# Gelu's half in banks of its own, table loads ahead, loads in three groups, and a new order of the queues

### What does this kernel compute?

```python
h = _layernorm(x) * (1 + ca) + sa
x = x + ga * attn(h)        # 16 heads of 8, twice: all tokens; tokens of the same nearest prototype
h = _layernorm(x) * (1 + cb) + sb
x = x + gb * ffn(h)
...
def _layer(x, wqkv, qs, ksc, wo, lg, lb, w1, b1, w2, b2):
    q, k, v = jnp.split(shift_token(x) @ wqkv, 3, axis=-1)      # 8 heads of 64
    q, k = rotary_xpos(l2norm(q) * qs, l2norm(k) * ksc)
    x = x + local_attention(q, k, v) @ wo                       # windows of 64, one look back
    h = layernorm(shift_token(x)) * lg + lb
    a, g = jnp.split(h @ w1 + b1, 2, axis=-1)                   # 341 each
    return x + (a * jax.nn.gelu(g, approximate=False)) @ w2 + b2
```

### What does the change do?

The hidden products of a layer become two operations, `gg` (Gelu's half, first) and `ga` (the other half), with two banks each where three banks held both. ScalarE's table loads are written into the queue's order by hand, ahead of the waits of the first operation that needs them. The inverse root of the first norm moves from ScalarE (and three VectorE steps) to a power on GpSimd. `f_h` and the choice of the segment are written with other operands. The transposed local probabilities lose 64 columns, and so does the first product on them. The loads come in three groups, and the rotary tables, the layers' biases and the scaling of their weights are worked out behind operations of batch 0. The planner's durations are new, it counts table loads and changes of TensorE's tile size, and all keys in `WHEN` are new.

```diff
-        op("ga", *v, on="pe", us=2.76, lag=0.2, after=[("f_h", b, 1 + l)],
-           opens=[("bank", "GA", *v, t) for t in range(HCH)] + [("gat", "GAT", *v), ("gel", "GELS", *v)], closes=[("HF", b, 1 + l)])
-        op("ga_gelu", *v, on="act", us=3.7, after=[("ga", *v)])
+        op("gg", *v, on="pe", us=1.38, lag=0.2, after=[("f_h", b, 1 + l)], opens=[("bank", "GG", *v, i) for i in range(2)],
+           closes=[("HF", b, 1 + l)])
+        op("ga", *v, on="pe", us=1.38, lag=0.2, after=[("f_h", b, 1 + l)], opens=[("bank", "GA", *v, i) for i in range(2)],
+           closes=[("HF", b, 1 + l)])
+        op("ga_gelu", *v, on="act", us=1.12, after=[("gg", *v)], opens=[("gel", "GELS", *v)], closes=[("GG", *v, i) for i in range(2)])
         for t in range(HCH):
-            op("ga_gate", *v, t, on="dve", us=0.395, after=[("ga_gelu", *v)] + ([("ga_gate", *v, t - 1)] if t else []), closes=[("GA", *v, t), *([("GELS", *v)] if t == HCH - 1 else [])])
+            op("ga_gate", *v, t, on="dve", us=0.395, after=[("ga_gelu", *v), ("ga", *v)] + ([("ga_gate", *v, t - 1)] if t else []),
+               opens=[] if t else [("gat", "GAT", *v)], closes=[[], [("GA", *v, 0)], [("GA", *v, 1), ("GELS", *v)]][t])
...
-        op("rstd", b, on="act", us=0.4, after=[("stats", b), ("norm", b - 1)])
+        op("xrstd", b, on="pool", us=1.1, after=[("stats", b), ("norm", b - 1)])
...
+            if on == "pe" and TILES.get(n[0]) != tile:
+                start = max(start, free[on] + DRAIN_US)
+            if on == "act" and TABLES.get(n[0], tables) != tables:
+                start = max(start, free[on] + TABLE_US)
...
+        if on == "pe":
+            us, first_us = PRODUCT_US[n[0]]
+            us = CLOCK * (us + (first_us if TILES.get(n[0]) != tile or start > free[on] + 0.03 else 0))
+            tile = TILES.get(n[0])
+        elif on == "act":
+            tables = TABLES.get(n[0], tables)
...
-PERIOD_US = 115.2741
+PERIOD_US = 87.2397
...
-    "ga": {(0,): 465.45, (1,): 538.9},
...
+    "gg": {(0,): 359.877, (1,): 408.827},
+    "ga": {(0,): 360.017, (1,): 409.386},
...
+                if n[0] in ahead:
+                    ahead.pop(n[0])()
...
-            for dst, src in ((wqk[:], w_qk), (wv[:], w_v), (pro[:], protos), (wo[:], w_o), (wf[:], w_f), (col[:], cols),
-                             (con[:, 0:c], consts[:, 0:c]), (rotary, consts[:, c:e]), (con[:, c:c + NT * NSEG], consts[:, e:CONST_W]),
-                             (qsc, qk_scale), (fqkv[:], w_qkv), (fwo[:], w_out), (fw1[:], w_1),
-                             (fw2[:], w_2), (ct, c_t), (wmod, w_mod)):
-                sp.dma_start(dst, src).then_inc(w_loaded, 16)
-
-            sp.wait_ge(set_dve, 5)
-            for m in range(2):
-                r = 64 * m + ROW_MAX
-                sp.dma_start(KA[r:r + 2, :, :], onesb[:, :].unsqueeze(1).broadcast_to([2, PAIRS, S])).then_inc(ones_loaded, 16)
+            for dst, src in ((ct, c_t), (wmod, w_mod), (con[:, 0:c], consts[:, 0:c]), (con[:, c:c + NT * NSEG], consts[:, e:CONST_W]),
+                             (col[:], cols), (wqk[:], w_qk), (pro[:], protos), (wo[:], w_o), (wf[:], w_f), (wv[:], w_v)):
+                sp.dma_start(dst, src).then_inc(first_loaded, 16)
+
+            def later_loads():
+                for dst, src in ((rotary, consts[:, c:e]), (qsc, qk_scale)):
+                    sp.dma_start(dst, src).then_inc(rope_loaded, 16)
+                sp.wait_ge(set_dve, 6)
+                for m in range(2):
+                    r = 64 * m + ROW_MAX
+                    sp.dma_start(KA[r:r + 2, :, :], onesb[:, :].unsqueeze(1).broadcast_to([2, PAIRS, S])).then_inc(ones_loaded, 16)
+                for dst, src in ((fqkv[:], w_qkv), (fwo[:], w_out), (fw1[:], w_1), (fw2[:], w_2)):
+                    sp.dma_start(dst, src).then_inc(layers_loaded, 16)
...
+                {"scatter": later_loads})
...
+            def xrstd(b):
+                settle("xrstd", b)
+                pool.wait_ge(*done("stats", b))
+                if b >= 1:
+                    pool.wait_ge(*done("norm", b - 1))
+                pool.tensor_scalar(xve[:], xmv[:, :, 1], LN_EPS, None, ALU.add).then_inc(pow_step, 1)
+                pool.wait_ge(pow_step, POWS[("xrstd", b)])
+                pool.tensor_tensor(xrs[:], xve[:], minus_half[:, :].broadcast_to([P, NT]), ALU.pow).then_inc(end("xrstd", b), 1)
...
-            def rstd(b):
-                act.wait_ge(*done("stats", b))
-                if b >= 1:
-                    act.wait_ge(*done("norm", b - 1))
-                act.activation(xln[:], xmv[:, :, 1], ACT.Ln, bias=bias[:, 0:1]).then_inc(rstd_step, 1)
-                act.wait_ge(rstd_step, b + 1)
-                act.activation(xrs[:], xln[:], ACT.Exp, scale=-0.5).then_inc(end("rstd", b), 1)
...
-                act.activation(PTs[:, slot("PTS", b, l, h)], bank("LT", b, l, h)[:, 0:3 * P], ACT.Copy).then_inc(end("lt_copy", b, l, h), 1)
+                act.activation(PTs[:, slot("PTS", b, l, h)], bank("LT", b, l, h)[:, 0:2 * P + WIN], ACT.Copy).then_inc(end("lt_copy", b, l, h), 1)
...
-                act.wait_ge(*done("ga", b, l))
-                last = turn_of("ga_gelu", b, l)
-                if last:
-                    for t in range(HCH):
-                        act.wait_ge(*done("ga_gate", *GELUS[last - 1], t))
+                for sm, n in freed("GELS", b, l):
+                    act.wait_ge(sm, n)
+                act.wait_ge(*done("gg", b, l))
                 for t in range(HCH):
                     m = HSZ[t]
-                    ins = act.activation(gel[0:m, t, :], bank("GA", b, l, t)[0:m, 0:S], ACT.Gelu, bias=cv(f"b1g{l}{t}")[0:m, :])
+                    ins = act.activation(gel[0:m, slot("GELS", b, l), t, :], bank("GG", b, l, t // 2)[0:m, S * (t % 2):S * (t % 2) + S],
+                                         ACT.Gelu, bias=cv(f"b1g{l}{t}")[0:m, :])
                 ins.then_inc(end("ga_gelu", b, l), 1)
-                act.preload_act_table_set(EXP_TABLES)
...
+            def table(name):
+                return "gelu_and_others" if name == "ga_gelu" else EXP_TABLES if name in ("st_exp", "f_rstd", "rnorm", "ls_exp") else None
...
+            loaded = EXP_TABLES
+            ahead = {"turn_copy": lambda: act.wait_ge(rope_set, 8), "ga_gelu": lambda: act.wait_ge(late_step, 14)}
+            for _, n in PLAN:
+                if n[0] in ahead:
+                    ahead.pop(n[0])()
+                if n[0] in steps:
+                    if table(n[0]) not in (None, loaded):
+                        loaded = table(n[0])
+                        act.preload_act_table_set(loaded)
+                    steps[n[0]](*n[1:])
...
-                dve.tensor_tensor(xr2[:], xrs[:], xrs[:], ALU.mult).then_inc(norm_step, 1)
-                dve.wait_ge(norm_step, 3 * b + 1)
-                dve.scalar_tensor_tensor(out=xr2[:], in0=xmv[:, :, 1], scalar=LN_EPS, in1=xr2[:], op0=ALU.add, op1=ALU.mult)\
-                    .then_inc(norm_step, 1)
-                dve.wait_ge(norm_step, 3 * b + 2)
-                dve.scalar_tensor_tensor(out=xr2[:], in0=xr2[:], scalar=-3.0, in1=xrs[:], op0=ALU.add, op1=ALU.mult)\
-                    .then_inc(norm_step, 1)
-                dve.wait_ge(norm_step, 3 * b + 3)
+                dve.wait_ge(*done("xrstd", b))
                 for t in range(NT):
-                    ins = dve.tensor_scalar(xn[:, t, :], xt[:, b % 2, t, :], xmv[:, t, 0:1], xr2[:, t:t + 1], ALU.subtract, ALU.mult)
+                    ins = dve.tensor_scalar(xn[:, t, :], xt[:, b % 2, t, :], xmv[:, t, 0:1], xrs[:, t:t + 1], ALU.subtract, ALU.mult)
...
-                dve.tensor_tensor(leq[:], lg, lmax[:].unsqueeze(2).broadcast_to([P, NT, NSEG]), ALU.is_ge).then_inc(hot_step, 1)
-                dve.wait_ge(hot_step, 4 * b + 2)
-                dve.tensor_tensor(lwt[:], leq[:], rev, ALU.mult).then_inc(hot_step, 1)
+                for t in range(NT):
+                    dve.scalar_tensor_tensor(out=lwt[:, t, :], in0=lg[:, t, :], scalar=lmax[:, t:t + 1], in1=rev[:, t, :],
+                                             op0=ALU.is_ge, op1=ALU.mult).then_inc(hot_step, 1)
...
+            def set_rope():
+                dve.wait_ge(rope_loaded, 16 * N_ROPE)
+                for l in range(LAYERS):
+                    for k in range(4):
+                        dve.scalar_tensor_tensor(out=rope[:, l, k], in0=rotary[:, P * k:P * k + P].rearrange("p (t d) -> p t d", t=NT),
+                                                 scalar=-1.0 if k < 2 else 1.0, in1=qsc[:, l, k, :].unsqueeze(1).broadcast_to([P, NT, FD]),
+                                                 op0=ALU.mult, op1=ALU.mult).then_inc(rope_set, 1)
+
+            def fold_layers():
+                dve.wait_ge(*done("fus", 0))
+                dve.wait_ge(late_full, 1)
+                fo = bank("FUS", 0)[:, S:2 * S]
+                for l in range(LAYERS):
+                    for t in range(HCH):
+                        m = HSZ[t]
```

(125 more changed lines are left out.)

305 lines of the change are left out of this document (127 added, 178 removed), and 18 rows, old and new, of the table WHEN.

### Where does the old version spend its time?

One profiled execution on the slowest core, in us unless ns is written; L12 is line 12 of the kernel. 1 busy time (PEld: TensorE's weight loads), 2 busy tenths in 40 slices (PEclk: granted clock), 3 DMA queues, 4 the chain that ended last, 5 costly groups with the idle time before them and its releaser, 6 DMA issues.

```text
span 3182.6 us, 62699 instructions
## 1 busy us (share of the span) xinstructions
PE 2648.7 (83%) x19213; PEld 1539.7 (48%) x19213; DVE 2218.5 (70%) x6133; ACT 2256.2 (71%) x5571; POOL 1118.6 (35%) x2060
## 2 busy tenths in 40 slices
PE   2688888888888888888888888888888888888876
PEld 2354455444445445545545445544445545445543
DVE  3566677777778877667777667876667776667753
ACT  0477777777777777777777777777777777777773
POOL 1133333343334334333333333433333333333331
PEclk7799999999999999999999999999999999999997
DMA  3111000111100011110011110011110011100000
GB/s 101 35 34 36 26 27 21 36 36 36 33 28 27 23 36 37 36 31 27 20 32 36 36 31 27 20 31 37 36 31 28 18 34 36 36 30 23 20 3 2
DMA packets 97415, 98.29 MB, mean 31 GB/s; under 512 B 7428, under 2 KB 83652, under 8 KB 96964
## 3 DMA queue, kind: packets, MB, share of 16 engines
q1 hardware_dynamic: 97092, 94.29, 9.5%
HBM read 59.62 MB, written 29.36 MB: 28 GB/s over the span
## 4 chain that ended last, share of the span: by engine, by line
PE 42%; ACT 21%; DVE 18%; issue 13%; POOL 2%; DMA 1%; SPq 1%; DVEq 0%; ACTq 0%; POOLq 0%
PE banks L1387 4%; PE banks L1420 4%; PE banks L1436 4%; PE banks L1447 3%; PE banks L1470 3%; ACT PT L823 3%; PE banks L1459 3%; PE banks L1299 3%; PE banks L1332 3%; PE banks L1410 3%; PE banks L1319 3%; DVE negm L1050 2%; PE banks L1412 2%; DVE rot L1144 2%; ACT gel L903 2%
## 5 line engine op out<-in xcount | busy, mean ns | idle before, releaser
L729 POOL TENSOR_SCALAR Pr<-Pr,rsum 128x128 f32<-128x128 f32 (+1 forms) x1024 | 395.3, 402 | 1073.8 <-DVE rsum L1175 1073.1
L1050 DVE TENSOR_REDUCE negm<-banks 128x4 f32<-128x1024 f32 x512 | 620.3, 1218 | 54.7 <-PE banks L1299 51.8
L823 ACT ACTIVATE PT<-banks 128x1024 f32<-128x1024 f32 x512 | 513.7, 1027 | 155.5 <-PE banks L1319 154.3
L761 POOL TENSOR_TENSOR rot<-qs,rope 128x256 f32<-128x256 f32 x512 | 390.9, 797 | 136.5 <-ACT qs L854 133.8
L1387 PE MATMUL banks<-fqkv,sh 128*128 128x512 f32 x768 | 377.8, 615 | 13.6 <-DVE rot L1144 8.8
L879 ACT ACTIVATE Pr<-Sm,nmx 128x128 f32<-128x128 f32 x512 | 203.8, 398 | 246.7 <-DVE nmx L1169 240.5
L1420 PE MATMUL banks<-con,Pr 128*128 128x128 f32 x1536 | 275.8, 289 | 40.3 <-POOL Pr L729 33.3
L748 POOL COPY sh<-yT 64x256 f32<-64x256 f32 x128 | 50.2, 393 | 731.2 <-DVE yT L1196 404.5
L1332 PE MATMUL banks<-PT,vaug 128*32 128x256 f32 x4096 | 288.7, 401 | 7.7 <-ACT PT L823 6.7
L1299 PE MATMUL banks<-KA,QA 56*128 56x256 bf16 x2048 | 214.7, 292 | 91.2 <-DMA KA<-scratch 28.4
L1319 PE MATMUL banks<-QA,KA 58*128 58x256 bf16 x2048 | 201.2, 282 | 88.4 <-ACT PT L823 62.4
(11 more groups left out here) (181 smaller groups left out, 5407.1 us busy)
## 6 DMA issues: line engine op xcount, KB each, us to landing
scratch<-parts SPq DMA_DIRECT2D x64, 384.0 KB, 2.8
QA<-scratch SPq DMA_DIRECT2D x128, 96.0 KB
KA<-scratch SPq DMA_DIRECT2D x128, 96.0 KB
QA<-scratch SPq DMA_DIRECT2D x128, 64.0 KB
KA<-scratch SPq DMA_DIRECT2D x128, 64.0 KB
xt<-x_dram SPq DMA_DIRECT2D x32, 128.0 KB, 2.8
QA<-scratch SPq DMA_DIRECT2D x128, 32.0 KB
KA<-scratch SPq DMA_DIRECT2D x128, 32.0 KB
```

What stands on the lines that cost most here:

```text
L729: ins = pool.tensor_scalar(v, v, rsum[:, s, t:t + 1], 1.0, ALU.mult, ALU.mult)
L761: ins = pool.tensor_tensor(r[:, :, hf * z:hf * z + hf], q[:, :, hf * (1 - z):hf * (1 - z) + hf], sn[:, :, hf * z:hf * z + hf].broadcast_to ...
L823: act.activation(PT[:, slot("P", b, p)], pair("ST", b, p), ACT.Exp).then_inc(end("st_exp", b, p), 1)
L1050: dve.tensor_reduce(negm[:, :, :, p], pair("S", b, p), AX.X, ALU.max, negate=True).then_inc(end("s_max", b, p), 1)
```

### How long did it take before?

| | |
|---|---|
| median of 3 runs | 3179.76 us (3176.21 to 3193.84) |
| profiled execution, its time / its span | 3184.37 / 3182.6 us |
| TensorE busy | 2648.7 us, 83% |
| ScalarE busy | 2256.2 us, 71% |
| VectorE busy | 2218.5 us, 70% |
| GpSimd busy | 1118.6 us, 35% |
| mean granted TensorE clock | 0.94 |
| chain that ended last | PE 42%, ACT 21%, DVE 18%, issue 13% |

### What was expected?

No engine is full; a chain of waits hopping between engines through fixed queue orders sets the end, one batch every 95.5 us. Sum: 3180 - 10 - 32 x (2.7 + 1.0 + 1.5) = 3004 us, range 2905 to 3115.

### What happened to the run time?

The edit saved 6.2% of the run time.

The changed kernel takes 2985.84 us (median of 3 runs, 2985.48 to 2988.76) against 3179.76 us, a ratio of 0.938 (95% interval 0.934 to 0.943): 194 us or 6.1% less. The forecast was 3004 us, range 2905 to 3115.

What follows compares the result with a forecast made beforehand.

Steps and rivals of the forecast that it cites:

- The start: Loads and set-up before batch 0: first load group and later folds start it some 15 us sooner, 10 us kept.
- Gelu and its table: Gelu, twice a batch: half the hidden products' wait and a table load off the chain, up to 5.4 us, 2.7 counted.
- Narrower tiles and lighter queues: Narrower transposes and products, rsqrt on GpSimd and fewer VectorE steps in each batch: 1 us a batch counted.
- The new order: Re-ordered engine queues, against TensorE's idle share of about 13 us a batch: 1.5 us a batch, the least certain term.
- The 82 us of TensorE time a batch taken as a floor: TensorE's busy time in each batch: 32 x 82 plus fill leaves no less than about 2740 us.
- The way to the other side: Gelu's tile takes four banks, score bank pairs come free later: 1 us more a batch, 3202 us; slower 0.08.

### Why was the prediction right, and which of its steps were not?

The time (3004 us forecast, 2986 measured) and the direction were right, and so was the main idea, that no engine is full and the waits between them set the pace. But the terms of the sum were off both ways and one of the largest was missing, so that the sum came within 18 us is in part luck. The main cause of the 194 us is in the new code and not in the new order: with the new code kept in the old order the kernel took 2998.8 us, with the old code in the new order 3312.5 us. By the trace it has two parts beside an earlier start of 12 us: a batch in which TensorE's clock does not fall takes 88.0 us for 91.7 (about 115 us in all), and the clock falls in far fewer batches (about 70 us).

- **The start**, forecast 15 us earlier and 10 us kept. The first transpose came 17.5 us earlier (18.68 for 36.22 us) and batch 0 ended 12.4 us earlier (253.6 for 266.0 us). The size is right, the reason for the 5 us taken back is not: it was put down to the later loads, but with the same loads and the old order batch 0 ended at 248.3 us, 17.7 us earlier. The 5 us went to the new order.
- **Gelu and its table**, forecast 2.7 us a batch, as half of 2 x (1.4 us for half of the hidden products + 1.3 us for a table load that follows the wait). Making Gelu wait for both halves again in the changed kernel cost 32 us, 1.0 us a batch (89.0 for 88.0 us where the clock does not fall). The table's part rested on a wrong reading: before the change the load already stood ahead of the wait (it ran from 1502.95 us, and Gelu followed at 1504.51 with 0.27 us idle). Moving only the return load in the kernel before changed 3163 to 3184 us, a ratio of 1.008. A load takes 1283 ns in the traces, and there are four a batch before and after. The Trainium skill, "ScalarE: Activation LUTs", section "What ACT_TABLE_LOAD costs", gives about 1283 ns for a load and adds about 1380 ns of drain for every switch. The traces agree with the load and show no such drain at these switches: the load starts 0.01 us behind Gelu's end (1505.72 us) and the exponential 0.01 us behind the load's (1507.01), and the measurement decides.
- **Narrower tiles and lighter queues**, forecast 1 us a batch. Putting the 64 dropped columns of the transposed probabilities back cost 21 us (0.7 us a batch), putting the old forms of the small steps back 43 us (1.4 us): 2.0 us together, twice the forecast. The forecast priced ScalarE's and TensorE's rows and gave VectorE's steps no price of their own.
- **The new order**, forecast 1.5 us a batch. Beside the new code it is worth 13 us in all: 0.6 us a batch, less the 5 us at the start. Where the clock does not fall it saves 0.9 us a batch (88.0 for 88.9), but 7 of 29 batches are again lengthened by over 1.5 us by a fall, where none was. Beside the old code it costs 4.2%.
- **The clock was not in the sum.** TensorE's clock fell to 0.50 twice a batch in the kernel before, for some 10 of 95.5 us, behind idle stretches of 1.97 us and of 1.09 and 0.57 us beside Gelu; batches without a fall took 91.8 us. Filling these stretches with products that nothing reads brought the kernel before from about 3175 to 3111 us, 64 us or a ratio of 0.979 (0.971 to 0.986). The changed kernel's mean clock is 0.976 for 0.940. The trace of the changed kernel shows its share there: its batches are 0.8 us longer in the mean than its undisturbed one, those of the kernel before 3.0 us, a difference of 2.2 us a batch or about 70 us, over a third of the gain. The forecast had nothing for it. The 82 us of TensorE time a batch taken as a floor held products at half clock, too: where the clock stays at 1.00 it is 78.1 us before and 76.4 us after.
- **The way to the other side**, four banks for the hidden products that make the scores' pairs come late, did not come; at the place where TensorE waited longest it was the other way round. With the three other parts put back in the old order, but Gelu's half still in banks of its own, the kernel took 3083 us, 97 us under the kernel before. There TensorE waits 1.06 us for banks that the gate leaves, where it had waited 1.97 us for an exponential queued behind Gelu's table load, and the first fall of the clock is gone.

The runs make a path from one kernel to the other, 3180, 3083, 2999 and 2986 us. The first step, from the kernel before to the new code with the old order and the old forms of three parts (Gelu's wait, the 64 columns, the small steps), is 97 us: 18 us at the start, about 20 us in undisturbed batches (91.0 for 91.7 us) and about 60 us in falls that no longer come (1.0 us a batch for 3.0). The new forms of the three parts bring 84 us more (undisturbed batches of 88.9 for 91.0 us), and the new order 13. These runs were not made side by side, and the kernel before had medians of 3163 to 3180 us beside them, so the sizes under some 20 us are the least sure. Taken back in the changed kernel instead, the three cost 32, 21 and 43 us alone and 113 us together. That banks carry the 60 us rests on one wait read in the traces, and on the return load being ruled out; whether Gelu's own banks or the planner's other slot choices did it is open.

### What carries over to other kernels?

Look at the granted clock batch by batch before pricing a change: where equal periods last 91.8 and 95.5 us, the difference is the clock. Waits of 1 to 2 us on another engine's queue cost 3.7 us of a batch behind them here. A cheap test is to fill the idle stretch with products that nothing reads. When a large result holds its banks until several engines are done, ask which product gets these banks next and what stands in front of that bank's last reader; splitting the result may serve the next user more than its own, though no run here parted the two.

An order found for one set of operations is no property by itself: tried on the old operations it lost 4%.

### What did the runs show of the hardware?

- The clock fell behind idle stretches of 1.97 us, and of 1.09 and 0.57 us, in a TensorE that was 86% busy (82.3 of 95.5 us), and not every time. In the kernel before the same 1.09 us stretch at 906 us had no fall behind it, and neither had the longer one at 853 us, where `w2` ran at full clock:

```profile
854.97 0.39 PE L1319 MATMUL banks<-QA,KA 58*128 58x256 bf16 x4 [1.98 <-ACT PT L823]
855.29 1.56 PE L1470 MATMUL banks<-gat,fw 128*128 128x256 f32 x6
```

The Trainium skill, "TensorE: Matmul & The Clock Gate", section "A second HAM failure mode: psum-queue depth-cycling", tells of a bf16 kernel whose clock oscillates between the two levels because TensorE is briefly idle between groups of products. These traces, of a kernel with fp32 products, agree in kind, with 10 us of 95.5 at the 1.2 GHz level. The changed kernel has such falls left, in about one batch in four:

```profile
1658.00:1660.00 2.00, 1.47 (x8) 0.73 (x9) 2.00 (x8) 1.34 (x7) 1.72 (x6) 0.53 0.00 0
1660.00:1662.00 2.00, 2.00 (x15) 1.52 (x15) 1.31 (x4) 1.82 (x8) 0.88 (x3) 0.50 0.00 0
```

- A VectorE step with both inputs in SBUF took twice its time beside GpSimd's products. The same instruction in the kernel before, first beside GpSimd's products, then with GpSimd idle, and GpSimd's row:

```profile
1555.75 0.85 DVE L1114 SCALAR_TENSOR_TENSOR hF<-lnF,xcF 128x256 f32<-128x256 f32 x1
...
1596.63 0.42 DVE L1114 SCALAR_TENSOR_TENSOR hF<-lnF,xcF 128x256 f32<-128x256 f32 x1
```

```profile
1552.39 4.80 POOL L761 TENSOR_TENSOR rot<-qs,rope 128x256 f32<-128x256 f32 x6
```

With one input in PSUM it took 424 to 426 ns in all 64 steps of the changed kernel, also beside GpSimd's product (at 1556.10 us); before, the 64 took 624 ns in the mean and 861 at most. The product in the choice of the segment, of 16 columns, took 955 ns in the mean in the kernel before and 192 ns where the changed kernel had this old form back. Before, it ends as GpSimd's instruction ends, at 1592.7 us:

```profile
1591.50 1.16 POOL L717 TENSOR_TENSOR rest<-qk,parts 128x512 f32<-128x512 f32 x1
1591.69 0.99 DVE L1026 TENSOR_TENSOR lwt<-leq,con 128x16 f32<-128x16 f32 x1
```

The Trainium skill, "SBUF — State Buffer", section "SBUF: two separate sides", says that a VectorE instruction with two SBUF inputs and a GpSimd instruction that reads SBUF take a shared pair of ports in turn: whichever starts first has it for its whole length and the other blocks. The trace agrees.

- The kernel before took 3142 to 3196 us over all its executions, which is of the size that the falls can make, 3.7 us in each batch that has them: it had a mean clock of 0.962 at 3142 us and of 0.937 at 3194 us. The kernel after, with few falls, lay within 3.3 us in its three runs. That the falls cause the spread was not tested.
